# Range flag by TensorE and VectorE, first head's stacks loaded ahead of it: a fused attention and gated LoRA kernel

**Profile.** How to read it: one execution, slowest core, us unless ns; L and a number is a source line. 1 busy time by engine, 2 the same in 40 slices (tenths; PEclk the granted TensorE clock), 3 DMA queues, 4 the chain that set the end, 5 groups by cost and what they waited for, 6 DMA issues and landing times.

```text
span 549.6 us, 8450 instructions
## 1 busy us (share of the span) xinstructions
PE 529.0 (96%) x3324; PEld 303.0 (55%) x3324; DVE 377.5 (69%) x448; ACT 336.5 (61%) x422; POOL 142.4 (26%) x103
## 2 busy tenths in 40 slices
PE   6999999999958999999999999999999999998997
PEld 6787888888844344344444434444434444335885
DVE  6476274553422878895877995877995887996654
ACT  3432433523206878887788887787887887886220
POOL 2550000000022406014506014506014506029440
PEclk9899999999996999999999999999999999999999
DMA  6980411403269402007203007202002000004552
GB/s 212 344 288 1 153 40 38 153 0 115 78 132 218 101 20 60 2 0 175 44 17 59 1 2 176 48 12 60 1 0 61 0 1 1 1 0 154 192 172 95
DMA packets 23575, 44.35 MB, mean 81 GB/s; under 512 B 2768, under 2 KB 3792, under 8 KB 23120
## 3 DMA queue, kind: packets, MB, share of 16 engines
q1 hardware_dynamic: 23536, 43.82, 28.0%
HBM read 28.87 MB, written 14.94 MB: 80 GB/s over the span
## 4 chain that ended last, share of the span: by engine, by line
PE 87%; DVE 3%; DMA 3%; issue 2%; POOL 2%; SPq 1%; ACT 1%; POOLq 0%; DVEq 0%
PE banks L677 28%; PE banks L701 23%; PE banks L588 10%; PE banks L737 8%; PE banks L605 8%; PE banks L698 4%; PE banks L711 2%; PE banks L558 2%; DMA g_all<-in_wq 1%; DMA q_stack<-shift_scr 1%; PE banks L574 1%; POOL y_s0l L456 1%; POOL prob L448 1%; DVE meanvar L787 0%; DVE stats L780 0%
## 5 line engine op out<-in xcount | busy, mean ns | idle before, releaser
L531 ACT ACTIVATE prob<-banks 128x1024 f32<-128x1024 f32 (+2 forms) x288 | 266.2, 975 | 73.5 <-PE banks L677 73.5
L958 DVE TENSOR_TENSOR acc<-acc,prob 128x2048 f32<-128x2048 f32 (+1 forms) x84 | 194.5, 2316 | 10.0 <-POOL prob L448 0.6
L677 PE MATMUL banks<-q_stack,k_stack 98*128 98x512 f32 (+1 forms) x560 | 167.4, 420 | 7.6 <-DMA q_stack<-shift_scr 7.6
L677 PEld LDWEIGHTS banks<-q_stack,k_stack 98*128 98x128 f32 x560 | 95.0, 190 | 135.7 <-ACT prob L531 111.4
L448 POOL TENSOR_SCALAR_AFFINE_SELECT prob<-prob 128x512 f32<-128x512 f32 x64 | 96.9, 1535 | 241.3 <-ACT prob L531 240.9
L701 PE MATMUL banks<-prob,v_all 128*32 128x512 f32 (+3 forms) x1280 | 150.2, 540 | 0.1
L701 PEld LDWEIGHTS banks<-prob,v_all 128*32 128x32 f32 x1280 | 30.1, 108 | 50.2 <-issue 46.0
L966 DVE STREAM_TRANSPOSE sumT<-banks 128x512 f32<-128x512 f32 x16 | 11.5, 717 | 51.1 <-PE banks L711 51.1
L958 DVE TENSOR_TENSOR acc<-prob 128x2048 f32<-128x2048 f32 (+1 forms) x16 | 34.4, 2150 | 0.9 <-POOL prob L448 0.9
L698 PE MATMUL banks<-prob,ones 128*32 128x128 f32 (+3 forms) x352 | 28.7, 395 | 2.1 <-POOL prob L448 1.1
L412 POOL PARTITION_ALL_REDUCE norm_max<-norm x1 | 0.4, 374 | 109.8 <-DVE norm L844 109.8
(11 more groups left out here) (137 smaller groups left out, 589.3 us busy)
## 6 DMA issues: line engine op xcount, KB each, us to landing
q_stack<-q_scr SPq DMA_DIRECT2D x48, 256.0 KB
x_re<-in_x SPq DMA_DIRECT2D x4, 1024.0 KB, 5.8
out<-o_st SPq DMA_DIRECT2D x16, 256.0 KB, 2.0
x_all<-in_x SPq DMA_DIRECT2D x3, 1024.0 KB, 15.0
k_stack<-k_scr SPq DMA_DIRECT2D x12, 256.0 KB, 7.3
x_all<-in_x SPq DMA_DIRECT2D x4, 256.0 KB, 3.8
g_all<-in_wq SPq DMA_DIRECT2D x1, 1024.0 KB, 8.0
g_all<-in_wT SPq DMA_DIRECT2D x1, 1024.0 KB, 13.1
```

The costliest lines, as they stand in the source:

```text
L531: a(p[:, g0:g1, c0:c0 + TB - first_q(k)], score_out(e), ACT.Exp, scale=SCALE).then_inc(S["exp_done"], 1)
L677: last = mm_(to[:, g - g0:g - g0 + n, :], keys, q_stack[j][:, g:g + n, first_q(k):TB], start=True, stop=True)
L958: v.tensor_tensor(to[:, :, q0:TB], before[:, :, q0:TB], p[:, :, c0:c0 + TB - q0], ALU.add).then_inc(S["added"], 1)
```

**Starting point.**

| | before |
|---|---|
| median of three runs | 551.69 us |
| the profiled execution's own time | 551.35 us |
| span of its trace | 549.6 us |
| TensorE matmul busy | 529.0 us, 96% |
| VectorE busy | 377.5 us, 69% |
| ScalarE busy | 336.5 us, 61% |
| GpSimd busy | 142.4 us, 26% |
| granted TensorE clock, mean | 0.988 |
| chain that ended last | PE 87%, DVE 3%, DMA 3%, issue 2%, POOL 2% |

**Computes.**

```python
xn = layernorm(x)                                   # x: 1 x 2048 x 512, float32
q, k, v = xn @ Wq, xn @ Wk, xn @ Wv                 # 16 query heads, 4 key heads, 32 wide
w = softmax(causal(q . k / sqrt(32)))
s = (w @ v) @ Wo
base = xn @ W.T + b
gates, idx = softmax(top2(xn @ gate_w.T + gate_b))  # 8 experts, rank 16
g = silu(base + sum(gates * (xn @ lora_A.T) @ lora_B.T [idx]))
out = x + s * g
```

**Modification.** The flag: VectorE caps the norms at 1e30, TensorE transposes the two norm columns to rows on one partition in the last block of stage A, and VectorE reduces, multiplies and compares there. GpSimd's three instructions are gone, and its fill of the stacks' shift rows comes ahead of its branch. The loads: the twelve query loads and three key loads of the first key head are issued right behind the stores of q and k, before SyncE reads the flag; its four loads of shift rows stay behind the flag. In the branch for large norms, the stacks that it overwrites are loaded anew.

```diff
+            def load_k(h, loaded):
+                for row, part in enumerate((0, 1, 0)):
+                    sp.dma_start(k_stack[h % 2][row * D:(row + 1) * D, :].bitcast(F32), k_scr[part, h]
+                                 ).then_inc(loaded, 16)
+            def load_q(h, j, loaded):
+                for row, part in enumerate((0, 0, 1)):
+                    sp.dma_start(q_stack[j][row * D:(row + 1) * D, :, :].bitcast(F32),
+                                 q_scr[part, h, :, :, j * TB:(j + 1) * TB].rearrange("g d t -> d g t")
+                                 ).then_inc(loaded, 16)
             sp.wait_ge(S["xn_ready"], NT)
+            sp.wait_ge(S["k_stored"], 2 * 16 * NB)
+            load_k(0, k_loaded[0])
+            sp.wait_ge(q_stored[0], 2 * 16 * NB)
+            for j in range(2):
+                load_q(0, j, q_loaded[j])
             sp.wait_ge(S["q_done"], KV * NB)
+            for j in range(2, NB):
+                load_q(0, j, q_loaded[j])
             sp.wait_ge(S["shift_zeroed"], 16)
-            sp.wait_ge(S["k_stored"], 2 * 16 * NB)
-            for h in range(KV):
+            for h in range(1, KV):
                 sp.wait_ge(q_stored[h], 2 * 16 * NB)
             with out_of_range(sp):
+                sp.wait_ge(k_loaded[0], 48)
+                for j in range(NB):
+                    sp.wait_ge(q_loaded[j], 48)
...
             for h in range(KV):
                 if h >= 2:
                     scored_to(h - 2, NB - 1)
-                for row, part in enumerate((0, 1, 0)):
-                    sp.dma_start(k_stack[h % 2]..., k_scr[part, h]).then_inc(k_loaded[h % 2], 16)
+                if h:
+                    load_k(h, k_loaded[h % 2])
                 for j in range(NB):
                     if h:
                         scored_to(h - 1, j)
-                    for row, part in enumerate((0, 0, 1)):
-                        sp.dma_start(q_stack[j]..., q_scr[part, h, ...]).then_inc(q_loaded[j], 16)
+                        load_q(h, j, q_loaded[j])
                     sp.dma_start(q_stack[j][SUM_ROWS:KROWS, :, :].bitcast(F32), shift_scr[j, h]
                                  ).then_inc(q_loaded[j], 16)
...
# GpSimd
-            pool.wait_ge(S["norm_made"], 2)
-            pool.partition_all_reduce(norm2_max[:, :], norm2[:, :], P, RMAX).then_inc(S["bound_chain"], 1)
-            pool.wait_ge(S["bound_chain"], 1)
-            pool.tensor_tensor(bound[:, :], norm2_max[:, 0:1], norm2_max[:, 1:2], ALU.mult).then_inc(S["bound_chain"], 1)
-            pool.wait_ge(S["bound_chain"], 2)
-            pool.tensor_scalar(flag[:, :], bound[:, :], (SAFE / SCALE) ** 2 / 1.05, None, ALU.is_gt
-                               ).then_inc(S["flag_made"], 1)
+            pool.wait_ge(S["xn_ready"], NT)
+            for s in range(2):
+                pool.memset(k_stack[s][SUM_ROWS:KROWS, :].bitcast(F32), 1.0).then_inc(S["stacks_made"], 1)
+            pool.wait_ge(S["stacks_made"], 2)
             with out_of_range(pool):
...
# TensorE, stage_a
                 for t in range(TT):
                     tokens(bank[t], t, wT_s, E, False)
+                    if last_block and t == 1:
+                        pe.wait_ge(S["norms_taken"], NB * 2)
+                        pe.wait_ge(S["bound_chain"], 1)
+                        for i in range(2):
+                            last = nc.tensor.transpose(bank[4][0:1, i * P:(i + 1) * P], norm2[:, i:i + 1], ident[:, :])
+                        last.then_inc(S["norm_flat"], 1)
...
# VectorE, stage_a
                 if last:
                     v.reduce_max(norm2[:, 0:1], qnorm[:, :], AX.X).then_inc(S["norm_made"], 1)
                     v.reduce_max(norm2[:, 1:2], knorm[:, :], AX.X).then_inc(S["norm_made"], 1)
+                    dve.wait_ge(S["norm_made"], 2)
+                    v.tensor_scalar(norm2[:, :], norm2[:, :], FULL, None, ALU.min).then_inc(S["bound_chain"], 1)
...
                 ins.then_inc(S["xa_made"], 1)
+                if last:
+                    dve.wait_ge(S["norm_flat"], 1)
+                    v.reduce_max(norm2_max[0:1, :], bank[4][0:1, 0:2 * P].rearrange("p (a t) -> p a t", a=2), AX.X
+                                 ).then_inc(S["bound_chain"], 1)
+                    dve.wait_ge(S["bound_chain"], 2)
+                    v.tensor_tensor(bound[0:1, :], norm2_max[0:1, 0:1], norm2_max[0:1, 1:2], ALU.mult
+                                    ).then_inc(S["bound_chain"], 1)
+                    dve.wait_ge(S["bound_chain"], 3)
+                    v.tensor_scalar(flag[0:1, :], bound[0:1, :], (SAFE / SCALE) ** 2 / 1.05, None, ALU.is_gt
+                                    ).then_inc(S["flag_made"], 1)
                 dve.wait_ge(S["xah_ready"], jb + 1)
```

More of the change, by code:

```diff
@@ L49 @@
 NEG = -3.0e38
+FULL = 1.0e30
 WARM_UP = 20
@@ L166, in program @@
             "gate_chain picked gate_diff gate_exp xa_made xaT_done xah_ready xal_ready f_done f_taken g_ready "
-            "norm_chain norm_made bound_chain flag_made "
+            "norm_chain norm_made norm_flat bound_chain flag_made "
             "range_loaded range_scored range_link causal_made range_reduced shift_made shift_stored "
@@ L341, in _ @@
                         sp.sem_inc(S["passed"], 1)
+                load_k(0, S["range_loaded"])
+                for j in range(SHIFT + 1):
+                    load_q(0, j, S["range_loaded"])
             def scored_to(h, j):
@@ L349, in _ @@
                     scored_to(h - 2, NB - 1)
-                for row, part in enumerate((0, 1, 0)):
-                    sp.dma_start(k_stack[h % 2][row * D:(row + 1) * D, :].bitcast(F32), k_scr[part, h]
-                                 ).then_inc(k_loaded[h % 2], 16)
+                if h:
+                    load_k(h, k_loaded[h % 2])
                 for j in range(NB):
@@ L355, in _ @@
                         scored_to(h - 1, j)
-                    for row, part in enumerate((0, 0, 1)):
-                        sp.dma_start(q_stack[j][row * D:(row + 1) * D, :, :].bitcast(F32),
-                                     q_scr[part, h, :, :, j * TB:(j + 1) * TB]
-                                     .rearrange("g d t -> d g t")).then_inc(q_loaded[j], 16)
+                        load_q(h, j, q_loaded[j])
                     sp.dma_start(q_stack[j][SUM_ROWS:KROWS, :, :].bitcast(F32), shift_scr[j, h]
@@ L435, in _ @@
                 pool.wait_ge(S["range_reduced"], KV * NB)
[L438 to L441, removed]
             for k in range(NS):
@@ L656, in _ @@
                         last.then_inc(S["range_scored"], 1)
+                pe.wait_ge(S["range_loaded"], KV * 48 * (NB + 1) + 48 + 48 * (SHIFT + 1))
             pe.wait_ge(S["stacks_made"], 2)
```

**Estimate beforehand.** TensorE was taken to bound the kernel, idle 7.55 us before the first scores. Start 5.4 us earlier plus clock 1.3, less 0.2 for the transposes, gave 6.5 us: 551.7 to 545.2 us, range 543.3 to 547.8.

**After the run.** Faster: a run takes 0.64% less time than it did.

The changed kernel takes 548.16 us (median of 12 runs, 546.76 to 550.04) against 551.66 us before (12 runs on the same chip, 550.31 to 552.72): 3.5 us less, a ratio of 0.9936 with a 95% interval of 0.9921 to 0.9951.

A forecast was written before the change was run, and what follows sets the result against it.

The forecast's parts named there:

- VectorE has finished its chain and makes the flag near 152 us.: End of stage A: VectorE ends its gate chain at 150.65 us, flag near 152; two transposes cost TensorE some 0.2 us.
- The fifteen loads end near 160 to 161.5 us, the shift rows land near 161.5, the scores start 5.4 us earlier.: Before the first scores: 3.93 MB at 213 to 229 GB/s, shift rows behind all; start gains 5.4 us, not 7.5.
- With an idle of about 2 us the clock should stay at 1.00, worth 1.3 us.: Behind the first scores' start: granted clock, before at 0.50 until 173 to 175 us, stays at 1.00; gain 1.3 us.
- The rest of the kernel moves up unchanged.: Behind the first scores' stretch: everything later only starts earlier, so 551.7 us falls by 6.5 us.
- The other side that was named: First scores: slower early loads queue shift rows until 167 us, clock falls, TensorE pays for transposes; 552.0 us, slower 0.03.

**Why the forecast had the direction right and the size wrong.**

The forecast was 545.2 us with a range of 543.3 to 547.8; measured were 548.16 us. It forecast 6.5 us less, and 3.5 came.

**Main cause of the measured outcome.** The gain is in the gap between the last gate matmul (the end of stage A) and the first score matmul, 7.55 us before and 3.89 us after, and the new place of the flag is enough for all of it. Before, the flag, which says whether the norms pass the bound, waited 7.04 us behind GpSimd's all-reduce and was ready at 154.69 us, and only then did SyncE start the loads that the first score matmul waits for. Made by TensorE and VectorE it is ready at 151.61. With this half of the change alone, all loads still behind the flag, the kernel took 547.2 us, ratio 0.9915 (0.9888 to 0.9942), no less a gain than the 0.9936 (0.9921 to 0.9951) of the whole. The early loads add nothing measurable to it. With them alone, the flag still on GpSimd, the kernel took 550.6 us, ratio 0.9975 (0.9954 to 0.9996), since beside full DMA engines GpSimd's 7.04 us became 13.77 and the flag came only at 162.5 us. With both halves, what holds the first score is the early loads: they fill the DMA engines with all four query stacks, and the last thing that it needs, 16 KB of shift rows that must follow the flag, takes 9.2 us from issue to landing (154.09 to 163.3). With only the key stack and query stack 0 ahead of the flag, TensorE's wait at the first scores shrank from 6.27 us to 51 ns and the gap to nothing, and the kernel took 546.15 us; behind finished loads the same 16 KB took 2.08 us.

**"VectorE has finished its chain and makes the flag near 152 us."** Right: 151.61, and both the chain for the gates and the last gate matmul (159.53 against 159.32) moved by the 0.2 us that the transposes were given.

**"The fifteen loads end near 160 to 161.5 us, the shift rows land near 161.5, the scores start 5.4 us earlier."** This step failed in size. The mechanism was right, the shift rows (16 KB that belong to the first query stack) do stand behind all fifteen early loads, but they landed at 163.3 and the start moved by 3.46 us. The queue itself ran nearly as forecast: the two packets of the shift rows start at 161.1 us, and by 161.6 all but 0.07 MB of the query loads had moved. What the sum had no term for is the time from there to the landing, 2.2 us. In the other kernels it was 1.05 us (only the first stack's loads ahead of the flag), 1.2 behind finished loads, 1.6 from a queue of their own beside full engines. Nor did all sixteen parts of a load end together: the last part of the last query load landed at 164.47, 1.1 us behind the one before it. Why the landing takes longer beside full engines stays open.

The place in the queue is a part of the wait: with the shift rows in a queue of their own TensorE went on 7.7 us behind the issue, not 9.3. Most of the rest it also waited there, beside full engines. The Trainium skill, "DMA: Bandwidth & Descriptors", section "Queues, rings and completion order", says that each DMA engine takes its queues in turn but drains a whole packet, typically 9 to 17 descriptors and at most 64, before it switches. An estimate by that page, at 220/16 = 13.8 GB/s for one engine and 2 KB a descriptor, is 2.5 us for 17 of them and 9.5 us for 64. In the trace the other queue's first packets moved 5.9 us behind the issue, between the two: above what the typical packet gives, within the limit.

**"With an idle of about 2 us the clock should stay at 1.00, worth 1.3 us."** This failed too. With a gap of 3.89 us the granted clock fell to 0.50 near 163.6 us; with one of 2.25 us (first shift rows from ScalarE's queue) it fell near 162, and with no gap, in the kernel without VectorE's branch, near 165.8. That the clock held for 5 us of idleness before did not mean that it would hold through a shorter one: behind the gap comes a stretch that ScalarE paces, and there it fell once even without a gap. It stood at 0.50 for 6.8 us instead of 10.2. But from the first score to the end of the first unit the kernel before took 12.7 us and the changed one 12.3, so this term was 0.4 us at most, not 1.3. With the 3.46 us of the start, from which the 0.2 us of the transposes are already taken, it makes the 3.9 us by which the first unit ended earlier.

**"The rest of the kernel moves up unchanged."** Right for this change: 370.0 and 369.3 us from the end of the first unit. It would not have held for a larger gain. With the gap closed, TensorE stood 3.04 us for VectorE's first add, which stood itself until 170.13 us, 9 us behind VectorE's branch on the flag; without that branch, and the code that it passes over, the add ran as soon as its data were masked, at 166.08, and the kernel took 542.8 us, ratio 0.9822 (0.9791 to 0.9853), against 546.2 with the branch. In the changed kernel the same add ran 8.9 us behind the branch, and as its data came late it stood only 0.5 us for that (169.08 against 168.6). The Trainium skill, "Runtime: NRT & Kernel Launch", section "Instruction fetch mechanics", says that a taken branch to code outside the loaded pages stands until that code is fetched by DMA. These two runs agree with a stall behind the branch; that it is a fetch was not shown.

The other side that was named, a start as late as 167 us and 552.0 us in all, did not happen. But it named the right danger, early loads that hold up the shift rows.

**What to carry to other kernels.**

When loads are pulled ahead of a decision, ask what must still be loaded behind it: that small transfer now meets DMA engines filled by one's own early loads. Pull ahead only what the next step needs, and issue the small transfer before the bulk that is needed later. Shortening one wait brings up those it covered, so look at every engine that passes the same branch. Put a term in the sum for the time from a transfer's last packet to its landing. And take no clock gain from the length of a gap alone: look at what paces the stretch behind it.

**What the runs showed of the hardware.**

- The gap behind GpSimd's all-reduce was 7.04 us with idle DMA engines and 13.77 us with full ones, while the all-reduce itself took 0.37 and 0.38 us. The Trainium skill, "GPSIMD Engine Reference", section "2.1 Instruction dispatch", says that the first call of a newly loaded GpSimd kernel pays about 6 us for code and shows no instruction for it. The 7.04 us of the idle case are near that, the 13.77 us are not.
- 16 KB landed in 2.08 us behind finished loads and in 9.2 us behind fifteen loads that were still running; in a queue of their own they still took nearly 6 us to their first packet. From the first packet to the landing it was 1.2, 2.2 and 1.6 us.
- SyncE's twelve query loads of 256 KB took 10.15 us to issue in the changed kernel, and in that time SyncE does nothing else: it read the flag at 153.4 us, 1.8 us after it was ready.
- The granted clock fell in every version of this stretch, but the length of the gap did not set when. With gaps of 7.55, 5.15, 3.89, 2.73, 2.25 and 0 us it fell 5.0, 5.0, 4.0, 2.0, 3.2 and 4.3 us behind the last gate matmul; where VectorE's late add stalled TensorE it fell only at 174, behind that stall.
